# Layer-1 cross attention: the shift split moved ahead of the variance sum, its rounded half made by a one-element maximum, and its transposes moved between value products and sums

**Profile.** How to read it: one execution, slowest core, us unless ns; L and a number is a source line. 1 busy time by engine, 2 the same in 40 slices (tenths; PEclk the granted TensorE clock), 3 DMA queues, 4 the chain that set the end, 5 groups by cost and what they waited for, 6 DMA issues and landing times. The chain is left out here.

```text
span 1978.5 us, 32373 instructions
## 1 busy us (share of the span) xinstructions
PE 1729.8 (87%) x10528; PEld 1346.9 (68%) x10530; DVE 1120.1 (57%) x2630; ACT 1113.8 (56%) x2300; POOL 285.8 (14%) x203
## 2 busy tenths in 40 slices
PE   7689999999999999999989997478989899885554
PEld 6478888888888888888848554267767677543322
DVE  3456665556666655566414213656777766437966
ACT  5367777777777777777603210035656565517622
POOL 2000000000000000000000000114445454501900
PEclk9799999999999999999999988689999999985567
DMA  7000000000000000000250221122222222630000
GB/s 268 3 6 7 3 5 5 5 3 5 5 5 3 5 5 5 3 5 4 88 204 20 107 96 49 32 71 60 68 61 71 55 64 61 224 113 1 1 1 11
DMA packets 53762, 89.41 MB, mean 45 GB/s; under 512 B 9489, under 2 KB 19225, under 8 KB 52514
## 3 DMA queue, kind: packets, MB, share of 16 engines
q1 hardware_dynamic: 53666, 88.17, 14.3%
HBM read 60.88 MB, written 0.52 MB: 31 GB/s over the span
## 5 line engine op out<-in xcount | busy, mean ns | idle before, releaser
L488 PE MATMUL cross_pc_ps<-layer_ctx_hl,cross_pt_hi 128*128 128x512 f32 x1024 | 371.4, 402 | 1.9 <-DVE cross_pt_lo L640 1.8
L640 DVE TENSOR_TENSOR cross_pt_lo<-cross_t_ps,cross_pt_hi 128x512 fp32r<-128x512 f32 x256 | 165.6, 687 | 333.3 <-ACT cross_pt_hi L583 333.3
L490 PE MATMUL cross_pc_ps<-layer_ctx_hl,cross_pt_lo 128*128 128x256 f32 x1024 | 287.0, 280 | 0.0
L1772 DVE TENSOR_REDUCE cross_chunk_max<-cross_ps 128x1 f32<-128x512 f32 (+1 forms) x256 | 172.8, 687 | 97.2 <-PE cross_ps L1521 95.2
L488 PEld LDWEIGHTS cross_pc_ps<-layer_ctx_hl,cross_pt_hi 128*128 128x128 f32 x1024 | 192.4, 188 | 47.8 <-ACT cross_pt_hi L583 2.5
L490 PEld LDWEIGHTS cross_pc_ps<-layer_ctx_hl,cross_pt_lo 128*128 128x128 f32 x1024 | 193.3, 189 | 3.7
L1647 ACT ACTIVATE layer1cross_probs<-cross_ps 128x512 f32<-128x512 f32 x256 | 145.9, 596 | 70.5 <-PE cross_ps L1551 63.5
L571 ACT ACTIVATE cross_probs<-cross_probs,cross_negmax 128x512 f32<-128x512 f32 x256 | 183.6, 731 | 2.3 <-DVE cross_negmax L662 2.3
L651 DVE CUSTOM_DVE_ANT_0 cross_probs<-cross_s_ps,cross_rrms 128x512 f32<-128x512 f32 x256 | 166.0, 684 | 18.0 <-PE cross_s_ps L468 9.5
L550 ACT ACTIVATE cross_sq_hi<-cross_k_ps 128x512 fp32r<-128x512 f32 x128 | 76.7, 599 | 171.6 <-PE cross_k_ps L447 171.6
L1458 POOL TENSOR_TENSOR cross_halves<-layer1cross_probs 128x512 f32<-128x512 f32 x120 | 152.7, 1299 | 13.9 <-ACT layer1cross_probs L1647 13.9
(11 more groups left out here) (362 smaller groups left out, 3659.1 us busy)
## 6 DMA issues: line engine op xcount, KB each, us to landing
cross_stacks<-cross_k_hi SPq DMA_DIRECT2D x256, 64.0 KB, 2.0
cross_stacks<-cross_k_lo SPq DMA_DIRECT2D x128, 64.0 KB, 2.0
queries_wq<-in_wq SPq DMA_DIRECT2D x4, 1024.0 KB, 8.8
queries_raw<-in_ctxT SPq DMA_DIRECT2D x4, 1024.0 KB, 7.9
queries_raw<-in_ctx SPq DMA_DIRECT2D x4, 1024.0 KB, 5.4
layer_rows_w<-in_wo SPq DMA_DIRECT2D x4, 1024.0 KB, 8.0
layer_wide_w<-in_wq_s SPq DMA_DIRECT2D x4, 1024.0 KB, 13.1
layer_rows_w<-in_wo_s SPq DMA_DIRECT2D x1, 4096.0 KB
```

The lines of the kernel that those rows point to most:

```text
L488: nc.tensor.matmul(pc_ps[:, q, :], pt_hi[:, q, cols], ctx_hl[:, tile, :], start=(tile == 0), stop=False)
L490: last = nc.tensor.matmul(pc_ps[:, q, 0:CD], pt_lo[:, q, cols], ctx_hl[:, tile, 0:CD], start=False, stop=(tile == NT - 1))
L640: nc.vector.tensor_tensor(pt_lo[:, q, :], t_ps[:, q, :], pt_hi[:, q, :].bitcast(F32), ALU.subtract).then_inc(ptlo_done, 1)
L1772: nc.vector.tensor_reduce(chunk_max[:, k, p % SPAN:p % SPAN + 1], ps[:, ring_bank("max", p, k), 0:width(p)], AX_X, ALU.max)\
```

**Starting point.**

| what | value |
|---|---|
| time, median of 3 runs | 1982.85 us (1980.13 to 1983.19) |
| profiled execution: its time / its span | 1980.2 us / 1978.5 us |
| the stage (line 1500's first to line 1825's last) | about 1287 to 1736 us |
| 1430 to 1530 us: PE / DVE / ACT / POOL busy | 91.26 / 71.38 / 60.52 / 51.71 us |
| 1430 to 1530 us: granted TensorE clock | 0.97 of full speed |
| line 1759 (variance sum), one | 0.69 us |
| lines 1664 and 1668 (ACT, logarithm and inverse root behind it), one each | 0.31 and 0.22 us |
| cast of line 1792, 16 times: least / median / most | 0.172 / 0.684 / 1.203 us |
| PE idle before line 1521, put down to ACT's queue at line 1685 (factors) | 3.1 us, 11 times |

**Reference program.**

```python
kv_dca = (y_dca @ Wkv_dca + bkv_dca)            # last 16 context tokens, an attention of their own
...
q = _ln((x @ Wq + bq).reshape(b, s1, H, HD), qn_w, qn_b)      # 256 queries, 16 heads of 32
kv = jnp.concatenate([y_main @ Wk + bk, y_main @ Wv + bv], axis=-1).reshape(b, s2, H, 2 * HD)
k = _ln(kv[..., :HD], kn_w, kn_b)                              # 4080 keys, layer norm over 32
v = kv[..., HD:]
ctx = softmax(q @ k^T * SCALE) @ v                             # per head
x = x + (ctx + ctx_dca) @ Wo + bo
```

**Change tried.** On DVE the split of the shift and the variance sum change places, and the rounded half is made by a reduction over one element instead of a copy. On PE the transposes of the shift, and in the next step that of the change of shift, are issued between the value products and the sums.

```diff
@@ TensorE @@
                 if 0 <= m < N:
                     values(m)
-                if 0 <= m - 1 < N:
-                    sums(m - 1)
                 if order.closes(p):
                     turn_shifts(p // SPAN, 0)
                     turn_shifts(p // SPAN, 1)
                 if order.closes(p - 1) and (p - 1) // SPAN % PER > 0:
                     turn_change((p - 1) // SPAN)
+                if 0 <= m - 1 < N:
+                    sums(m - 1)
@@ VectorE, split_shifts @@
-                then_wait_shift(nc.vector.tensor_copy(shift_parts[:, :, 0].bitcast(F32R), new))
+                then_wait_shift(nc.vector.tensor_reduce(shift_parts[:, :, 0].bitcast(F32R), new.unsqueeze(2), AX_X,
+                                                        ALU.max))
@@ VectorE, the loop of steps @@
-                if n < N:
-                    variances(n)
                 if order.closes(p):
                     split_shifts(p // SPAN)
                 if n < N:
+                    variances(n)
                     keys_normed(n)
                 if order.closes(p):
                     copy_shifts(p // SPAN)
```

**Predicted.** TensorE was taken as the stage's busiest engine, running dry twice per closing step behind VectorE's chain. Savings of 10.6 us and some 2 us sum to 12.6 us, giving 1970.5 us, range 1966 to 1977.

**Effect.** The kernel now needs 0.84% more time.

The changed kernel takes 1997.67 us (median of 6 runs, 1994.97 to 2000.36), the kernel before 1981.49 us (median of 6, 1977.46 to 1983.20). The ratio is 1.0084, 95% interval 1.0072 to 1.0096: 16 us slower, where 12.6 us faster had been forecast. The profiled execution took 2000.36 us with a span of 1998.7 us, 20.2 us above that of before. All of it arises in the stage: it begins at 1287.0 us before and at 1286.6 us after, while its last instruction begins at 1736.00 us before (line 1825) and at 1757.63 us after (line 1826).

What follows compares the result with a forecast made beforehand.

Steps and rivals of the forecast that it cites:

- maximum and difference add 0.35, the change of shift 0.4: VectorE's shift split after the minimum: these durations, then variance sum 0.69 and inverse deviation 0.65, multiplying keys at about 1482.0, not 1482.81.
- 0.8 us from one closing step: Keys multiplied earlier on VectorE: 0.8 us saved in each of 12 closing steps, about 0.25 in the four without a minimum.
- The one-element maximum: VectorE's rounded half in the shift split: expected to take about 0.17 us where the cast took 1.20 us.
- The 10.6 us: TensorE's waits for the split and the copy of the shift, 19.2 us in all, were to shrink by 10.6 us.
- some 2 us: The factor's transposes ahead of the sums should hide some 2 us of the 3.1 that TensorE waits for ScalarE.
- The way to the other side: Minimum still falls into a full GpSimd addition, ahead of the variance sum: keys 0.5 us later per closing step, 1991 us.

**Why the prediction was wrong.**

**The main cause.** In seven of the sixteen steps that close a span, VectorE's two subtractions of the shift split (the difference and the change of shift) ran into two GpSimd additions of 1.25 us and took 0.99 and 1.56 us instead of 0.17 and 0.42 us. The change had put both ahead of the variance sum, on which the keys' normalising and the copy of the shift depend, and TensorE waits for that copy. It idled 2.16 us at a stretch, and its granted clock averaged 0.51 to 0.76 of full speed over the next 7 us behind six of the seven gaps (behind one it stayed at 1.00). With only the second subtraction moved behind the copy, the kernel took 1976.79 us instead of 1997.67: 20.9 us hang on one instruction's place, more than the whole loss of 16. With the variance sum alone put back ahead of the split it took 1978.89 us. With GpSimd's additions cut to one column and every VectorE instruction left as it is, both subtractions were back at 0.17 and 0.42 us and the kernel took 1959.20 us, a time to which the shorter additions of all other steps contribute.

**The step that failed.** The forecast said that "maximum and difference add 0.35, the change of shift 0.4", durations read in the order of before. There, in the step that it read, the two subtractions run after the cast, which itself lasts until GpSimd's second addition ends, so they find GpSimd idle; 0.17 and 0.42 us were a consequence of the wait ahead of them. The change took that wait away and moved the two 2.3 us earlier (the difference begins 0.71 us behind the last maximum, not 3.02), into GpSimd's additions; the forecast kept their durations. It put the keys' multiplication about 2.6 us behind found, the reduction that opens the split; it came 4.30 us behind. With the additions cut to one column it came 2.32 us behind. The rule as the runs show it: the subtractions with both operands in SBUF last until a running GpSimd addition is over, the reductions do not (0.16 and 0.17 us in the midst of one). The Trainium skill, SBUF — State Buffer, Who interferes with whom, says: "A DVE instruction with two SBUF inputs contends with a GpSimd instruction that reads SBUF". The trace agrees, with 0.99 us where the same subtraction takes 0.17 us beside an idle GpSimd.

**One step stood for all.** The forecast took 0.8 us from one closing step and gave it to twelve, and about 0.25 us to the other four. In the kernel before, the cast took 1.20 us in eight of the sixteen only, and one of these, the last, has no keys behind it. In eight others it took 0.17 us, so there was no wait to remove, and the new order only put the variance sum and ScalarE's work behind the split. What this costs by itself was not measured. In a step where both subtractions stayed at 0.17 and 0.42 us, the keys were multiplied 2.43 us behind the last maximum, not 1.54 us. The 10.6 us that the forecast took off TensorE's waits for the split and for the copy became 8.0 us more: 27.2 us against 19.2.

**The one-element maximum.** It took 0.16 us where the cast took 1.20, as forecast, and gained nothing: put alone into the kernel before it gave 1980.66 us against 1980.30. The difference behind it waited 1.00 us for the same addition.

**TensorE's order.** The forecast gave some 2 us to moving the transposes ahead of the sums. The 3.1 us of waiting for the factors disappeared. With TensorE's old order put back into the changed kernel it was 2.8 us slower, 2000.51 us. The kernel before took 1978.89 us with TensorE's new order and the one-element maximum, and 1980.66 us with the maximum alone. Both differences point the way of the forecast and neither is clear of the noise.

**The clock was not in the sum.** The forecast counted idle time only. Eight extra matmuls in each of the seven gaps left VectorE as late as it was, kept the clock at 1.00 behind them and took 9.2 us off the changed kernel. The 8.0 us more of waiting and these 9.2, less the 3.1 of the factors, make an estimate of 14.1 of the 16.2 us; the rest was not taken apart. The Trainium skill, TensorE: Matmul & The Clock Gate, Part 1, describes two levels of clock, of which 1.2 GHz is the one after idling; this agrees with 0.51 behind the gap of the step shown, and one gap of the same 2.16 us left the clock at 1.00.

**The way to the other side** that the forecast named was the right kind, a wait for GpSimd ahead of the variance sum, but it named the minimum. The minimum was the one that hardly waited (0.17 to 0.21 us in ten of its twelve steps). The forecast gave this way 8 us, and "slower" a chance of 0.03.

**What to carry to other kernels.**

Before a VectorE instruction is moved, look at what GpSimd runs at its new place: here one with two operands in SBUF cost what was left of GpSimd's instruction, and two in a row met two of them, at 8 elements per partition as at 256. A duration read right behind a wait for GpSimd is the duration with GpSimd idle. Keep such instructions behind the work on which another engine depends. Look at more than one step before a saving is multiplied by their number, and price a longer gap of TensorE with the slower matmuls that can follow it.

**What the runs showed of the hardware.**

- A subtraction of 8 elements per partition takes 0.17 us with GpSimd idle and up to 1.01 us within its addition; one of 256 elements takes 0.42 and 1.56 us. In the pair, the first ends with GpSimd's first addition and the second 0.3 us behind GpSimd's second.
- A one-element maximum of the same 8 elements took 0.16 us within an addition, where a cast took up to 1.20 us; in the kernel before, this only handed the wait to the subtraction behind it.
- Seven gaps of 2.16 us on TensorE in one execution were followed by 7 us at a mean granted clock of 1.00 once, 0.76 three times and 0.51 to 0.64 three times, so the length of the gap alone does not tell the fall. Behind a step with gaps of 0.83 and 0.71 us, behind one with 0.68 us, and behind one with 1.44 us, the clock stayed at 1.00. Matmuls whose result nobody reads, put into the seven gaps, made the changed kernel 9.2 us faster.
